# Start-up of a fused convolution and attention kernel: who empties the first banks, and in what order TensorE begins

### What is the reference?

```python
x = x + _L0_conv_ref(_gn(x), ...)              # 8 images of 16 x 16 pixels, 64 channels
t = _to_tokens(x)
t = t + _L1_attn_ref(_ln_t(t), ...)
t = t + _L1_ffn_ref(_ln_t(t), ...)             # 16 experts, the best 2 of each token

def _dcnv4(x, dw_w, dw_b, om_w, om_b, vp_w, vp_b, op_w):      # _L0_conv_ref
    xdw = depthwise_3x3(x, dw_w) + dw_b
    om = (xdw @ om_w + om_b).reshape(n, h, w, G, KK * 3)      # 8 groups, 9 taps
    offset, mask = om[..., :2 * KK].reshape(n, h, w, G, KK, 2), om[..., 2 * KK:]
    value = (x @ vp_w + vp_b).reshape(n, h, w, G, GC)
    # py, px: tap position plus offset; bilinear sampling of value
    out = jnp.einsum('nhwgkc,nhwgk->nhwgc', sampled, mask).reshape(n, h, w, c)
    return out @ op_w
```

### Which lines change?

The first image's 14 evacuations come in another order, and one absolute value (X, 3) goes from VectorE to ScalarE, as do the turns of `b` for pairs 2 and 3 (ScalarE computes the hat itself, so the sign of those masks changes). Each pair's fills signal two semaphores, one for each half of the groups. The value job moves ahead of the first offsets, and the next image's first offset job ahead of the first sampling. The first sampling waits only for the banks that each of its halves writes, the second for the rest. Ten matmuls whose result nobody reads follow the statistics.

```diff
+WARM_UP = 10
-        a_filled = [sem(f"a_filled{k}") for k in range(PAIRS)]
+        a_filled = [[sem(f"a_filled{k}_{h}") for h in range(2)] for k in range(PAIRS)]
...
-        FIRST = [(kind, k) for k in range(PAIRS) for kind in (Y, M, X) if (kind, k) != (X, PAIRS - 1)]
-        BY_ACT = [job for job in FIRST if job[0] == Y]
-        BY_DVE = [job for job in FIRST if job[0] != Y]
+        FIRST = [(Y, 0), (M, 0), (X, 0), (Y, 1), (M, 1), (X, 1), (Y, 2),
+                 (M, 2), (X, 2), (Y, 3), (M, 3), (X, 3), (M, 4), (Y, 4)]
+        BY_ACT = [job for job in FIRST if job[0] == Y or job == (X, 3)]
+        BY_DVE = [job for job in FIRST if job not in BY_ACT]
+        TURNED = 2
+        FIRST_B = PAIRS - TURNED
...
-                          .then_inc(a_filled[k], 16)
+                          .then_inc(a_filled[k][m // 2], 16)
...
+            def emptied(t):
+
+                for r in (7 + 2 * t, 8 + 2 * t):
+                    if FIRST[r] in BY_ACT:
+                        pe.wait_ge(rep_out, BY_ACT.index(FIRST[r]) + 1)
+                    else:
+                        pe.wait_ge(first_out, BY_DVE.index(FIRST[r]) + 1)
...
-                    if v == 0:
-                        pe.wait_ge(rep_out, len(BY_ACT))
-                        pe.wait_ge(first_out, len(BY_DVE))
-                    if v in (0, 2, 4, 6):
+                    if v < 2:
+                        emptied(2 * v)
+                    if v in (0, 2):
                         pe.wait_ge(first_hat, v // 2 + 1)
-                    if v == 8:
-                        pe.wait_ge(b_done, 1)
+                    if v in (4, 6, 8):
+                        pe.wait_ge(b_done, (2, 3, 1)[v // 2 - 2])
...
+                    if isinstance(i, int) and i == 0 and v == 0 and m == 2:
+                        emptied(1)
...
                 for v in range(BATCHES):
+                    if first_image and v == 0:
+                        job(0, i, par, slab, made)
                     sample(v, i, par)
-                    job(2 * v, i, par, slab, made)
+                    if not first_image or v:
+                        job(2 * v, i, par, slab, made)
...
+            for k in range(WARM_UP):
+                pe.matmul(ps_d[:, 0:PIX], pair, x_turned[:, k % SLABS, :, :].rearrange("p y x -> p (y x)"),
+                          start=True, stop=True)
+            pe.wait_ge(gn_steps, 5)
+            values(0, 0)
             pe.wait_ge(start_in, 16)
-            pe.wait_ge(gn_steps, 5)
             offsets(0, 0, 0, 0)
             offsets(1, 0, 0, 0)
-            values(0, 0)
...
-                for k in range(PAIRS):
-                    bank = first_bank(FIRST.index((Y, k)))
-                    act.wait_ge(rep_ps, FIRST.index((Y, k)) + 1)
+                for kind, k in BY_ACT:
+                    bank = first_bank(FIRST.index((kind, k)))
+                    act.wait_ge(rep_ps, FIRST.index((kind, k)) + 1)
...
+                act.wait_ge(first_out, BY_DVE.index((X, 2)) + 1)
+                for k in range(TURNED, PAIRS - 1):
+                    v = b[0][:, pair_taps(k), :]
+                    act.activation(v, v, ACT.Relu, bias=1.0, scale=-1.0).then_inc(b_done, 1)
...
-                if w % 4 == 0:
-                    dve.wait_ge(a_filled[v // 2], 16 * DUOS * (i + 1))
+                if w % 4 < 2:
+                    dve.wait_ge(a_filled[v // 2][h], 16 * 2 * (i + 1))
...
-                sign = -1.0 if k < PAIRS - 1 else 1.0
+                sign = -1.0 if k < TURNED else 1.0
...
                 first_out_mask(k)
-                if k < PAIRS - 1:
+                if (X, k) in BY_DVE:
                     first_abs(k)
+                if k < TURNED:
                     first_turn(k)
```

More of the change, by code:

```diff
@@ L335, in sample @@
                 if isinstance(i, int) and i == 0:
-                    if v == 0:
-                        pe.wait_ge(rep_out, len(BY_ACT))
-                        pe.wait_ge(first_out, len(BY_DVE))
-                    if v in (0, 2, 4, 6):
+                    if v < 2:
+                        emptied(2 * v)
+                    if v in (0, 2):
                         pe.wait_ge(first_hat, v // 2 + 1)
-                    if v == 8:
-                        pe.wait_ge(b_done, 1)
+                    if v in (4, 6, 8):
+                        pe.wait_ge(b_done, (2, 3, 1)[v // 2 - 2])
                 elif v in (0, 2, 4, 6, 8):
-                    pe.wait_ge(b_done, PAIRS * i + (1, 3, 4, 5, 2)[v // 2] - (PAIRS - 1))
+                    pe.wait_ge(b_done, PAIRS * i + (1, 3, 4, 5, 2)[v // 2] - (PAIRS - FIRST_B))
                 if positive(WPI * i + 2 * v - 1):
@@ L489, in copy_rep @@
                 if kind == Y and positive(n):
-                    act.wait_ge(a_filled[k], 16 * DUOS * n)
+                    for half in a_filled[k]:
+                        act.wait_ge(half, 16 * 2 * n)
                 if kind == X and k == 0 and positive(WPI * (n - 1)):
@@ L515, in first_reps @@
             def first_reps():
-                for k in range(PAIRS):
-                    bank = first_bank(FIRST.index((Y, k)))
-                    act.wait_ge(rep_ps, FIRST.index((Y, k)) + 1)
+                for kind, k in BY_ACT:
+                    bank = first_bank(FIRST.index((kind, k)))
+                    act.wait_ge(rep_ps, FIRST.index((kind, k)) + 1)
                     if k < PAIRS - 1:
-                        act.activation(a[:, pair_taps(k), :].rearrange("p t x -> p (t x)"), bank, ACT.Abs)\
+                        dst = a if kind == Y else b[0]
+                        act.activation(dst[:, pair_taps(k), :].rearrange("p t x -> p (t x)"), bank, ACT.Abs)\
                            .then_inc(rep_out, 1)
@@ L525, in first_reps @@
                         act.activation(b[0][:, TAPS - 1, :], bank[:, PIX:2 * PIX], ACT.Abs).then_inc(rep_out, 1)
-                    act.wait_ge(rep_out, k + 1)
-                    v = a[:, pair_taps(k), :]
-                    act.activation(v, v, ACT.Relu, bias=1.0, scale=-1.0).then_inc(a_hat, 1)
+                    if kind == Y:
+                        act.wait_ge(rep_out, BY_ACT.index((kind, k)) + 1)
+                        v = a[:, pair_taps(k), :]
+                        act.activation(v, v, ACT.Relu, bias=1.0, scale=-1.0).then_inc(a_hat, 1)
                 v = b[0][:, TAPS - 1, :]
                 act.activation(v, v, ACT.Relu, bias=1.0, scale=-1.0).then_inc(b_done, 1)
+                act.wait_ge(first_out, BY_DVE.index((X, 2)) + 1)
+                for k in range(TURNED, PAIRS - 1):
+                    v = b[0][:, pair_taps(k), :]
+                    act.activation(v, v, ACT.Relu, bias=1.0, scale=-1.0).then_inc(b_done, 1)
             def reps(n, npar, slab):
```

### What did one profiled run look like?

One profiled execution on the slowest core, in us unless ns is written; L12 is line 12 of the kernel. 1 busy time (PEld: TensorE's weight loads), 2 busy tenths in 40 slices (PEclk: granted clock), 3 DMA queues, 4 the chain that ended last, 5 costly groups with the idle time before them and its releaser, 6 DMA issues. The chain is left out here.

```text
span 463.5 us, 9728 instructions
## 1 busy us (share of the span) xinstructions
PE 411.4 (89%) x3276; PEld 232.7 (50%) x3276; DVE 337.9 (73%) x733; ACT 258.5 (56%) x568; POOL 141.0 (30%) x172
## 2 busy tenths in 40 slices
PE   0649999999999999999998447989999999999995
PEld 0523344343543434434331235867676777777663
DVE  3475987879878798787889545769687776868652
ACT  2633663656636566465630055476767677676752
POOL 2342323224232342223300145123232423323322
PEclk9976999999999999999999755699999999999998
DMA  8078792966829578294780150000000000000000
GB/s 253 4 164 226 165 227 66 222 159 161 227 61 226 147 165 235 54 230 131 179 232 1 45 228 0 2 0 2 2 0 13 1 1 13 1 2 1 11 3 11
DMA packets 28409, 44.91 MB, mean 97 GB/s; under 512 B 6864, under 2 KB 11088, under 8 KB 27984
## 3 DMA queue, kind: packets, MB, share of 16 engines
q1 hardware_dynamic: 28368, 44.39, 37.7%
HBM read 6.11 MB, written 0.52 MB: 14 GB/s over the span
## 5 line engine op out<-in xcount | busy, mean ns | idle before, releaser
L641 DVE TENSOR_TENSOR prod<-ps_t,a_rep 128x1024 f32<-128x1024 f32 x128 | 151.9, 1218 | 38.8 <-PE ps_t L351 37.9
L351 PE MATMUL ps_t<-b,vt 32*128 32x512 f32 x512 | 74.9, 655 | 7.5 <-DVE mask L678 5.6
L746 POOL TENSOR_TENSOR a<-a,mask 128x512 f32<-128x512 f32 (+1 forms) x40 | 46.8, 1169 | 85.0 <-ACT a L507 80.9
L371 PE MATMUL ps_d<-prod,keep 128*32 128x512 f32 x512 | 68.9, 610 | 0.3
L1200 POOL TENSOR_TENSOR total<-total,share 128x256 f32<-128x256 f32 x56 | 40.8, 729 | 87.4 <-DVE share L1094 87.0
L301 PEld LDWEIGHTS ps_m<-om_r,sel 128*128 128x128 f32 x192 | 28.9, 188 | 75.3 <-ACT mask L486 28.2
L1078 DVE TENSOR_TENSOR hidden<-ps_h,gated 128x256 f32<-128x256 f32 x128 | 51.4, 415 | 4.1 <-ACT gated L1293 2.4
L1293 ACT ACTIVATE gated<-ps_h 128x256 f32<-128x256 f32 x128 | 47.9, 388 | 7.5 <-PE ps_h L1413 1.1
L301 PE MATMUL ps_m<-om_r,sel 128*128 128x256 f32 x192 | 49.2, 334 | 0.0
L1094 DVE TENSOR_TENSOR share<-ps_yf,factor 128x256 f32<-128x256 f32 x56 | 23.7, 423 | 30.7 <-ACT factor L1287 13.1
L1413 PE MATMUL ps_h<-xf,w_h 128*128 128x256 f32 x128 | 43.7, 342 | 2.0 <-ACT gated L1293 2.0
(11 more groups left out here) (150 smaller groups left out, 674.5 us busy)
## 6 DMA issues: line engine op xcount, KB each, us to landing
a_rep<-a SPq DMA_DIRECT2D x128, 256.0 KB, 4.7
a_rep<-a SPq DMA_DIRECT2D x32, 128.0 KB
w_f<-in_w SPq DMA_DIRECT2D x2, 1024.0 KB, 5.8
start<-in_start SPq DMA_DIRECT2D x1, 1344.0 KB, 7.9
x_turned<-in_x_turned SPq DMA_DIRECT2D x1, 512.0 KB, 3.7
t_tok<-in_x SPq DMA_DIRECT2D x1, 512.0 KB, 9.7
w<-in_w SPq DMA_DIRECT2D x1, 512.0 KB, 7.6
select_f<-in_select SPq DMA_DIRECT2D x1, 512.0 KB, 8.4
```

Of the source, the lines that this page charges most:

```text
L351: mm = pe.matmul(out, vt[par][r, v % 2, :, :, :].rearrange("p j y c -> p (j y c)"), b[par][r, pair_taps(v // 2), :].rearrange("p t x -> p ...
L371: mm = pe.matmul(ps_d[r, :], fold[:, v % 2, :], p, start=v == 0, stop=False, skip_group_check=True)
L641: dve.tensor_tensor(p[:, :, :], t[:, :, :], a_rep[par][:, ms, pair_taps(v // 2), :].rearrange("p m t x -> p m (t x)"), ALU.mult).then_inc( ...
L746: pool.tensor_tensor(v, v, mask[(PAIRS * par + k) % 2][:, 0:wide, :], ALU.mult).then_inc(a_done, 1)
```

### How fast was the old version?

| | |
|---|---|
| time, median of 3 runs | 465.24 us (464.5 to 465.62) |
| profiled execution, its own time | 465.35 us |
| span of its profile | 463.5 us |
| TensorE matmuls busy | 411.4 us, 89% |
| VectorE busy | 337.9 us, 73% |
| ScalarE busy | 258.5 us, 56% |
| GpSimd busy | 141.0 us, 30% |

### What was expected?

The prediction took TensorE to bound the kernel once the pipeline runs, so time won in the first image reaches the end. It summed 3 + 3 + 1 (clock) less 1 (fills) to 6 us, hence 459 us, range 455.5 to 462.5.

### Faster or slower?

Run time went down by 1.3%.

The changed kernel takes 458.85 us (median of 4 runs, 456.82 to 460.85) against 464.87 us for the kernel before beside it (464.13 to 465.62): a ratio of 0.987 with a 95% interval of 0.9822 to 0.9919. The profiled execution took 458.27 us with a span of 456.5 us, 7.0 us less than the span before. The new kernel also spreads more: 4.0 us between its runs, where the kernel before spreads by 1.5 us.

What follows compares the result with a forecast made beforehand.

Steps and rivals of the forecast that it cites:

- The first sampling starts near 29, 3 us earlier, because VectorE loses work: First image: two turns, one absolute value and the last mask's wait (0.41) no longer delay the first sampling: 3 us.
- One offset job of 2.07 us and a wait of 0.93 us leave the stretch behind the first sampling, 3 us: Between first and second sampling: one job moves into earlier idle time, ScalarE copying beside it: about 3 us.
- 1 us of the clock comes back in this stretch: Samplings and reduction in the first image: less idle time keeps the granted clock up in part: 1 us gained.
- The 2.8 us named for a clock that holds: Full gain for two samplings and a reduction if the clock held; doubted, so only 1 us entered the sum.
- 1 us is lost to the fills: VectorE can use the second pair only near 35, and the next image's evacuations wait for late fills: 1 us lost.
- the sum of 459 us: Forecast time of the whole kernel, from 3 + 3 + 1 of the clock, less 1 for the fills: 6 us.
- the two wrong terms of 1 us: First image: 1 us gained from the clock and 1 us lost to late fills.
- the two right ones: First image: 3 us from the earlier first sampling and 3 us from the offset job and wait taken out behind it.
- The way to slower: Kernel start: ten fillers hold TensorE 9.4 us, offsets start 4 us late or more: near 467; chance of slower 0.03.

Runs made afterwards that it cites:

- the run whose clock was at 1.00 from 25 us on: The changed kernel with the next image's first offset job put back behind the first sampling, filler kept: 460.99 us, ratio 0.9899.

### Why was the prediction right, and where its steps were not?

**The main cause.** In the first image TensorE, which bounds the kernel later on, starts the first sampling 3.7 us earlier (28.29 instead of 32.03 us) and then goes from the first to the third sampling in 7.68 instead of 10.76 us, as one offset job of the next image stands ahead of the first sampling and no longer behind it. Together the third sampling starts 6.8 us earlier, 6.4 us are left at the last sampling, the span of the profiled execution is 7.0 us shorter, and the medians go from 464.87 to 458.85 us, by 6.0. The runs show that these two things make the whole gain: a kernel with neither of them and without the ten filler matmuls, but with the fills signalled by halves, the value job ahead and the new order of the evacuations, took 465.32 us (ratio 0.9995 to the kernel before); with the early release added (the finer wait and the lighter list of VectorE together) 461.52 us; with the early job added too 457.85 us. The profiled spans of these three are 463.3, 460.4 and 457.9 us. What the halves, the value job and the order are worth on top of the early release, no run shows. The filler's part lies between nothing by the medians and 1.4 us by the spans (457.9 to 456.5).

**"The first sampling starts near 29, 3 us earlier, because VectorE loses work": right in size, but the reason given is not needed.** With two turns and one absolute value given back to VectorE the first sampling still started at 28.24, though VectorE's list of evacuations ran until 31.2. With the sampling made to wait for all evacuations as well, it started at 31.92, released by the last mask. So the finer wait, for the banks that a sampling writes instead of for all of them, is enough to move it. The prediction counted that wait at 0.41 us, the last mask alone. Its own reason may be enough too: in the changed kernel VectorE's list ends at 27.60, ahead of the early job's end, so that by this trace a wait for all evacuations would have been over as well. No run has the lighter list with the old wait. The kernel with only VectorE's work given back did take 461.43 us, but its trace places most of that loss in a later image, and what the lighter list itself is worth stays open.

**"One offset job of 2.07 us and a wait of 0.93 us leave the stretch behind the first sampling, 3 us": right.** The stretch shrank by 3.08 us. What the prediction left out is the price: the early job now holds up the first sampling. Without the filler, moving the job back let the first sampling start at 28.17 instead of 29.20, yet the third started at 39.55 instead of 37.10.

**"1 us of the clock comes back in this stretch": wrong.** The granted clock fell to 0.50 all the same, near 25.5 us instead of 28.9, and was back near 35.7 instead of 42.6. The two samplings and the offset job took 2.09, 2.09 and 2.07 us, as before. (The 2.8 us named for a clock that holds is by the rows 2.6, 0.95 for each sampling and 0.73 for the reduction; the offset job between them, 2.07 us at 0.50 and 1.13 at 1.00, was left out.) Without the filler the time was 457.85 us, not to be told from 458.85. The filler did speed up what stood right behind it (the trace's first clock record, of 1.00, comes at 11.8 us instead of 24.2 without it, and the first offsets took 1.99 us instead of 3.75). But it ended late enough that they started at 15.68 instead of 15.34, and with TensorE idle for 2.2 us ahead of the replication (the spreading of the offsets over the partitions) and 2.0 us behind it, the clock fell again in the second gap. In the traces 0.6 us of lead was left at the replication (19.91 instead of 20.48) and 1.1 us at the third sampling.

**"1 us is lost to the fills" (the DMA copies of `a` that VectorE multiplies by): wrong for this kernel.** VectorE waits for no fill in the first image of the changed kernel; its multiplications wait for TensorE alone, and the next image's evacuations on ScalarE do too. The limit is real but lies close behind: in the run whose clock was at 1.00 from 25 us on, the second multiplication waited 1.62 us for its replica; in the kernel without the filler and with the early job put back it waited 0.59 us. That the sum of 459 us came out to 0.2 us is luck: the two wrong terms of 1 us cancelled, and the two right ones measured 6.8 us instead of 6, where the medians differ by 6.0.

**The way to slower did not happen.** The ten fillers were feared to hold TensorE for 9.4 us at the pace of the first offsets, 0.47 us a record. They took 6.35 us, and 6.80 to 7.57 in three other kernels, as their pace rose while they ran. The first offsets so started 0.3 to 1.6 us later than the 15.34 us without a filler and then ran nearly twice as fast (1.99 us instead of 3.75).

**What stays open** is the spread of the changed kernel (456.82 to 460.85 us) and of the one without a filler (455.64 to 459.7), of which only one execution each has a trace. The fastest execution of either had the highest mean clock (0.952 and 0.958, the others 0.944 to 0.954). Where the clock falls in the first 40 us differs between the traced kernels; that it sets the spread is not shown.

### What carries over to other kernels?

When a stage's first step waits for all of a list though it needs part of it, look at which buffers it writes and wait for those; that brought the first sampling from 31.92 to 28.24 us (0.45 of it from an earlier start) and the time from 463.37 to 461.43 us, with the same work on every engine. A job with a round trip to another engine is best issued where its own engine waits anyway, even when it then delays the next step a little: it cost 1.0 us in front, saved 2.45 us two steps later and brought the time from 461.52 to 457.85 us. Before a clock effect is put into a sum, ask whether the idle gaps behind the filler are gone; here they were not, and comparisons between kernels had to be made on pairs whose clock fell at the same place.

### What did the runs show of the hardware that was not expected?

**With the filler the clock rises sooner and falls sooner, and not at the same time in each kernel.** In the four traced kernels with a filler the first record of a granted clock of 1.00 came at 11.8, 12.6, 13.4 and 14.3 us, and the fillers took 6.35, 6.80, 7.14 and 7.57 us in the same order; the clock then first fell at times from 19.5 to 25.5 us, and in two of them a second time near 30. In the four without a filler the first record came at 22.1 to 26.0 us, and the clock fell once in the first 40 us, between 27.6 and 29.4 us. The Trainium skill (TensorE: Matmul & The Clock Gate, section "What's actually happening") says that the clock's monitor runs free of when a kernel starts, so that the point of transition varies from run to run. The traces agree in so far as the same ten fillers, started at 8.1 to 8.2 us, saw that record 2.5 us apart.

**Twenty more records at the start go with a standstill 100 us later.** All four traced kernels with the filler have a gap inside the output job that TensorE runs in the fourth image, ended by nothing that the profile shows ("issue"); the four without it, the kernel before among them, have none. These rows are that job in the timeline, first of the changed kernel, then of the one without the filler:

```profile
121.29 0.41 PE L293 MATMUL ps_m<-keep,d_sb 128*128 128x64 f32 x2 [0.17 <-DVE v_sb L652]
...
122.40 0.88 PE L293 MATMUL ps_m<-keep,d_sb 128*128 128x64 f32 x6 [0.70 <-issue]
```

```profile
123.05 1.08 PE L293 MATMUL ps_m<-keep,d_sb 128*128 128x64 f32 x8
```

The gaps were 0.70, 1.15, 1.38 and 0.85 us, at records 3 or 4 of 8 of the same job, in the first pass of TensorE through its loop. From the second to the third sampling of that image it is 5.6 us in the changed kernel and 4.7 in the one without the filler, so 0.9 us of the filler's lead is given back here. In two of the four the clock fell to 0.50 behind the gap, and from the second to the fourth sampling it took 10.4 and 10.8 us instead of the 8.5 of the changed kernel. A possible reading is the loading of instructions, which the longer program puts at another place: the Trainium skill (Runtime: NRT & Kernel Launch, section "Instruction fetch mechanics") says that an engine's sequencer fetches its program in blocks through a DMA queue of its own, at a cost that is mostly hidden. All eight traces have one 16 KB transfer of an instruction queue close to that job (120.1 to 121.0 us in the changed kernel, 122.4 to 123.3 us in the one without the filler), so the transfer by itself does not tell the kernels apart. No run changed the program's length without changing the clock too, so that cause is not shown; where it holds, the cost was not hidden here.
